# A four-layer graph network on 8 cores: new order of the opening loads, shorter hold, new engine orders and PSUM homes

### What does this kernel compute?

```python
def reference(x, adj, nodemask, ...):          # x, adj: (128, 128, 128)
    h = relu(layernorm(x))
    x = x + L0(h)     # relu(concat([h, (adj / (adj.sum(-1) + 1e-8)) @ h]) @ weight + bias)
    h = relu(layernorm(x))
    x = x + L1(h)     # 5 times: m = h @ weight[l]; agg = (adj != 0).T @ m; h = gru_cell(agg, h)
    h = relu(layernorm(x))
    x = x + L2(h)     # xn = layernorm(h) * gamma + beta; L = I - s_out * adj * s_in
                      # softplus(xn @ W_self + (L @ xn) @ W_neigh)
    h = relu(layernorm(x))
    x = x + L3(h)     # relu(((1 + eps) * h + adj @ h) @ W1 + b1) @ W2 + b2
    return x
```

### Which lines change?

The second x is loaded directly behind the first, once two fillers have run, and not five; the fold, hh, L0 and column packs follow. A new wait, second_wave, holds all other loads until L0's weights have landed: adjT0, x2, x3, the other adjT, the adj, and last the late pack. TensorE runs 24 more fillers after the start in place of 18, and a pair of fillers in the tail is gone. The written orders of all four compute engines are changed throughout (the opening of each is shown), some turns on SyncE swap, and nearly every use of a PSUM bank has another bank. No computation is added or removed beyond the fillers.

```diff
-BANK_OF = dict(l0_turn="Z H I R".split(),
-               l0_products="Z T Z J".split(),
-               l0_owns="T R H J".split(),
-               l0_sum="I Q H T".split(),
-               message_n="I I T I J I J T J T X I J I X T I T I T".split(),
-               out_turn="J X J R".split(),
-               lap_turn="R J X I".split(),
-               l2_turn="X Q H X Q".split(),
-               l2_products="R Q Q Z T".split(),
-               l2_sum="J Q J Z X".split(),
-               mix="R R J Q Q".split(),
-               hide0="J T Z H I".split(),
-               hide1="H Q H R I".split(),
-               project="H R X J Q".split(),
+BANK_OF = dict(l0_turn="T H H H".split(),
+               l0_products="Z I J I".split(),
+               l0_owns="Q H I T".split(),
+               l0_sum="R R H T".split(),
+               message_n="I I T I J I T I T I J X J I T I J X X Z".split(),
+               out_turn="X J J I".split(),
+               lap_turn="R X J T".split(),
+               l2_turn="T Q H J Q".split(),
+               l2_products="I T R T Z".split(),
+               l2_sum="Q I R X Z".split(),
+               mix="R Z J J Z".split(),
+               hide0="Z T X T Q".split(),
+               hide1="T I Q H J".split(),
+               project="H I I R H".split(),
                fold="J X X J X".split(),
-               add_rows="Q Z H I".split())
+               add_rows="I Z T Q".split())
...
+            def second_wave():
+
+                sp.wait_ge(l0_loaded, 16)
+
...
-            load_x(0); pace_loads(); load_fold(); load_hh(); load_x(1); load_l0(); load_columns(); load_x(2); load_adjT(0)
-            load_x(3); load_late(); load_adjT(1); load_adjT(2); load_adjT(3); load_adj(0); load_adj(1); load_adj(2)
-            load_adj(3); turn_high(2); turn_low(2); turn_high(4); turn_low(4); turn_high(5); turn_low(5); turn_high(7)
-            turn_low(7); turn_high(8); turn_low(8); turn_high(9); turn_low(9); turn_high(10); turn_low(10); turn_high(11)
-            turn_low(11); turn_high(12); turn_low(12); turn_low(13); turn_high(13); turn_low(14); turn_high(14)
-            turn_high(15); turn_low(15); turn_high(16); turn_low(16); turn_high(17); turn_low(17); turn_high(18)
...
+            load_x(0); pace_loads(); load_x(1); load_fold(); load_hh(); load_l0(); load_columns(); second_wave()
+            load_adjT(0); load_x(2); load_x(3); load_adjT(1); load_adjT(2); load_adjT(3); load_adj(0); load_adj(1)
+            load_adj(2); load_adj(3); load_late(); turn_high(2); turn_low(2); turn_high(4); turn_low(4); turn_high(5)
+            turn_low(5); turn_high(7); turn_low(7); turn_high(8); turn_low(8); turn_high(9); turn_low(9); turn_high(10)
+            turn_low(10); turn_low(11); turn_high(11); turn_high(12); turn_low(12); turn_high(13); turn_low(13)
+            turn_high(14); turn_low(14); turn_high(15); turn_low(15); turn_low(16); turn_high(16); turn_high(17)
...
-            identity(); root0(0); root0(1); add_bias(0); root0(2); root0(3); add_bias(1); root1(0); add_bias(2)
...
+            identity(); root0(0); root0(1); add_bias(0); root0(2); add_bias(1); root0(3); root1(0); add_bias(2)
             node_low(0); root1(1); state_low(0); node_low(1); root1(2); state_low(1); keep(0); add_bias(3); state_low(2)
...
-            constants(); statistics0(0); variance0(0); extreme_of_fold(); extreme_of_hh(); statistics0(1); variance0(1)
-            peak_of_row(); bound_of_folds(); peak_of_all(); scales(); scales_bounded(); scales_inverted(); statistics0(2)
-            scales_set(); variance0(2); sum_rows(0); scales_last(); invert_rows(0); statistics0(3); variance0(3)
-            gather(0); scale_mask(); close0(0); statistics1(0); sum_rows(1); invert_rows(1); variance1(0); split_low(0)
-            split_low(1); gather(1); close0(1); statistics1(1); nonzero(0); variance1(1); sum_rows(2); sum_rows(3)
-            column_sums(0); column_sums(1); column_sums(2); column_sums(3); invert_rows(2); invert_rows(3)
...
+            statistics0(0); constants(); variance0(0); statistics0(1); variance0(1); extreme_of_fold(); extreme_of_hh()
+            peak_of_row(); bound_of_folds(); peak_of_all(); column_sums(0); scales(); scales_bounded(); scales_inverted()
+            statistics0(2); scales_set(); scales_last(); variance0(2); statistics0(3); sum_rows(0); variance0(3)
+            invert_rows(0); gather(0); close0(0); statistics1(0); variance1(0); sum_rows(1); invert_rows(1); split_low(0)
+            gather(1); split_low(1); close0(1); sum_rows(2); nonzero(0); sum_rows(3); statistics1(1); column_sums(1)
+            variance1(1); column_sums(2); column_sums(3); invert_rows(2); aggregate_low(0); gather(2); close0(2)
...
-            first_table(); normal0(0); l0_rowsT(0); l0_own(0); normal0(1); l0_neigh(0); split_high(0); l0_rowsT(1)
-            normal0(2); l0_own(1); l0_neigh(1); l0_rowsT(2); split_high(1); normal0(3); l0_own(2); normal1(0)
-            node_high(0); l0_rowsT(3); l0_neigh(2); state_high(0); l0_neigh(3); aggregate_high(0); normal1(1)
-            node_high(1); gate_r(0); state_high(1); split_high(2); gate_z(0); gate_n(0); aggregate_high(1); l0_own(3)
-            state_high(2); normal1(2); gate_r(1); node_high(2); state_high(3); gate_z(1); aggregate_high(2); gate_n(1)
...
+            first_table(); normal0(0); normal0(1); l0_rowsT(0); l0_rowsT(1); l0_own(0); l0_neigh(0); split_high(0)
+            l0_own(1); split_high(1); normal0(2); l0_neigh(1); l0_rowsT(2); normal0(3); l0_own(2); normal1(0)
+            node_high(0); l0_rowsT(3); l0_neigh(2); state_high(0); aggregate_high(0); l0_neigh(3); normal1(1)
+            node_high(1); l0_own(3); split_high(2); gate_r(0); state_high(1); gate_z(0); gate_n(0); aggregate_high(1)
+            state_high(2); normal1(2); gate_r(1); node_high(2); gate_z(1); state_high(3); aggregate_high(2); gate_n(1)
...
-                warm("T", 5).then_inc(first_fillers, 1)
+                warm("T", 2).then_inc(first_fillers, 1)
...
-            start_fillers(); warm("T", 18); fold(0); fold(1); l0_turn(0); row_of_extremes(); l0_owns(0); spread_peak()
-            l0_products(0); add_rows(0); l0_turn(1); l0_sum(0); l0_owns(1); l0_products(1); l0_turn(2); add_rows(1)
-            l0_sum(1); l0_owns(2); l0_products(2); add_rows(2); l0_turn(3); add_rows(3); transposes(0); l0_products(3)
-            aggregate(0); l0_sum(2); l0_owns(3); state_r(0); message_r(0); transposes(1); state_h(0); state_z(0)
-            message_z(0); message_n(0); l0_sum(3); aggregate(1); state_h(1); fold(2); state_r(1); fold(3); message_r(1)
...
+            start_fillers(); warm("T", 24); fold(0); l0_turn(0); fold(1); row_of_extremes(); l0_turn(1); l0_owns(0)
+            spread_peak(); l0_products(0); l0_owns(1); add_rows(0); l0_sum(0); l0_products(1); add_rows(1); l0_turn(2)
+            l0_sum(1); l0_owns(2); add_rows(2); l0_turn(3); add_rows(3); l0_products(2); transposes(0); l0_products(3)
+            aggregate(0); l0_sum(2); l0_owns(3); message_n(0); state_r(0); message_r(0); state_h(0); transposes(1)
+            state_z(0); message_z(0); aggregate(1); l0_sum(3); state_h(1); fold(2); fold(3); state_r(1); message_r(1)
...
```

More of the change, by code:

```diff
@@ L247, in turn_low @@
                 sp.dma_start_transpose(graphs(node_lo[g][:]), state_lo[g][:]).then_inc(lo_turned[g], 16)
-            load_x(0); pace_loads(); load_fold(); load_hh(); load_x(1); load_l0(); load_columns(); load_x(2); load_adjT(0)
-            load_x(3); load_late(); load_adjT(1); load_adjT(2); load_adjT(3); load_adj(0); load_adj(1); load_adj(2)
-            load_adj(3); turn_high(2); turn_low(2); turn_high(4); turn_low(4); turn_high(5); turn_low(5); turn_high(7)
-            turn_low(7); turn_high(8); turn_low(8); turn_high(9); turn_low(9); turn_high(10); turn_low(10); turn_high(11)
-            turn_low(11); turn_high(12); turn_low(12); turn_low(13); turn_high(13); turn_low(14); turn_high(14)
-            turn_high(15); turn_low(15); turn_high(16); turn_low(16); turn_high(17); turn_low(17); turn_high(18)
-            turn_low(18); turn_high(19); turn_low(19)
+            load_x(0); pace_loads(); load_x(1); load_fold(); load_hh(); load_l0(); load_columns(); second_wave()
[4 more added lines that the diff above has]
+            turn_high(14); turn_low(14); turn_high(15); turn_low(15); turn_low(16); turn_high(16); turn_high(17)
+            turn_low(17); turn_high(18); turn_low(18); turn_high(19); turn_low(19)
             for p, part in enumerate(PIECES):
@@ L333, in node_low @@
                 nc.gpsimd.tensor_tensor(node_lo[g][:], across(rows, GROUPS[g]), node_hi[g][:], ALU.subtract).then_inc(node_ready, 1)
-            identity(); root0(0); root0(1); add_bias(0); root0(2); root0(3); add_bias(1); root1(0); add_bias(2)
+            identity(); root0(0); root0(1); add_bias(0); root0(2); add_bias(1); root0(3); root1(0); add_bias(2)
             node_low(0); root1(1); state_low(0); node_low(1); root1(2); state_low(1); keep(0); add_bias(3); state_low(2)
```

(107 more changed lines are left out.)

### What does the profiler show before the change?

The page is one execution under the profiler, slowest core; times in us unless marked ns, Lnnn a source line. Parts: engine busy times, 40 slices in busy tenths (PEclk is TensorE's granted clock), DMA queues, the critical chain, the costliest instruction groups (busy, mean ns, idle before and its releaser), DMA issues.

```text
span 167.7 us, 3169 instructions; the slowest of 8 cores (163.5 to 167.7 us)
## 1 busy us (share of the span) xinstructions
PE 157.1 (94%) x1024; PEld 103.7 (62%) x1024; DVE 131.2 (78%) x424; ACT 122.2 (73%) x219; POOL 100.0 (60%) x107
## 2 busy tenths in 40 slices
PE   7869999989899989999999999999999998999992
PEld 2339999755354545555545445545664687989992
DVE  1284689988978796887697789998999999967422
ACT  3316689977989877778676868659979996787630
POOL 1216356659485895999964996757624831578200
PEclk9996599999999999999999999999999999999999
DMA  2899800000403303323414204131111000001103
GB/s 63 209 181 332 295 8 0 0 2 0 67 0 63 65 4 63 63 60 67 67 36 90 45 21 103 22 65 31 31 38 31 0 4 2 0 0 66 63 0 125
DMA packets 20591, 9.97 MB, mean 59 GB/s; under 512 B 17888, under 2 KB 18400, under 8 KB 20576
## 3 DMA queue, kind: packets, MB, share of 16 engines
q1 hardware_dynamic: 20576, 9.78, 24.3%
HBM read 4.54 MB, written 1.05 MB: 33 GB/s over the span
## 4 chain that ended last, share of the span: by engine, by line
PE 46%; DVE 15%; ACT 11%; issue 4%; DMA 2%; SPq 1%; POOL 1%; DVEq 0%
PE ps_Z L881 3%; PE ps_Z L883 3%; PE ps_Z L882 3%; PE ps_R L881 3%; PE ps_R L883 3%; PE ps_R L882 3%; DVE rgate L483 3%; ACT hid L721 2%; DMA node_lo<-state_lo 2%; PE ps_H L881 2%; PE ps_Q L901 2%; PE ps_H L882 2%; PE ps_H L883 2%; DVE ps_I L496 2%; DVE ps_I L490 2%
## 5 line engine op out<-in xcount | busy, mean ns | idle before, releaser
L274 POOL TENSOR_TENSOR norm_rstd<-norm_var,minus_half 128x4 f32<-128x4 f32 (+1 forms) x18 | 17.5, 971 | 29.7 <-DVE norm_var L360 19.8
L300 POOL TENSOR_TENSOR state_lo<-state,state_hi 128x512 f16<-128x512 f32 x20 | 23.2, 1159 | 12.5 <-ACT state_hi L694 12.0
L305 POOL TENSOR_TENSOR kept<-zgate,state 128x512 f32<-128x512 f32 x20 | 25.5, 1280 | 5.0 <-ACT zgate L709 4.8
L646 ACT ACTIVATE rows<-x,norm_shift,norm_rstd 128x128 f32<-128x128 f32 x48 | 19.8, 487 | 5.4 <-POOL norm_shift L277 5.4
L483 DVE SCALAR_TENSOR_TENSOR rgate<-ps_H,bhn,rgate 128x512 f32<-128x512 f32 x20 | 14.9, 746 | 5.9 <-ACT rgate L703 5.6
L709 ACT ACTIVATE zgate<-ps_Z,brz,gscale 128x512 f32<-128x512 f32 x20 | 15.5, 776 | 4.9 <-PE ps_Z L883 4.5
L703 ACT ACTIVATE rgate<-ps_R,brz,gscale 128x512 f32<-128x512 f32 x20 | 15.4, 771 | 4.4 <-PE ps_R L883 4.2
L477 DVE TENSOR_TENSOR agg_lo<-ps_Q,agg_hi 128x512 f16<-128x512 f32 x20 | 13.6, 682 | 2.3 <-ACT agg_hi L698 2.3
L694 ACT ACTIVATE state_hi<-state 128x512 f16<-128x512 f32 x16 | 10.0, 628 | 4.3 <-DVE state L502 4.3
L698 ACT ACTIVATE agg_hi<-ps_Q 128x512 f16<-128x512 f32 x20 | 11.9, 595 | 1.7 <-PE ps_Q L902 1.5
L350 DVE BATCH_NORM_STATS2 norm_stats<-x 128x6 f32<-128x128 f32 x48 | 10.5, 279 | 3.3 <-DMA x<-x_in 3.1
(11 more groups left out here) (314 smaller groups left out, 470.0 us busy)
## 6 DMA issues: line engine op xcount, KB each, us to landing
x<-x_in SPq DMA_DIRECT2D x4, 256.0 KB, 6.9
adjT<-adjT_in SPq DMA_DIRECT2D x4, 256.0 KB, 8.4
adj<-adj_in SPq DMA_DIRECT2D x4, 256.0 KB, 8.0
out<-hid SPq DMA_DIRECT2D x3, 256.0 KB, 2.5
fold_pack<-fold_in SPq DMA_DIRECT2D x1, 512.0 KB, 5.0
late_pack<-late_in SPq DMA_DIRECT2D x1, 448.0 KB, 9.6
node_hi<-state_hi SPq DMA_TRANSPOSE x16, 2.5
node_lo<-state_lo SPq DMA_TRANSPOSE x16, 2.5
```

Source lines behind the costliest of these rows:

```text
L274: nc.gpsimd.tensor_tensor(at(n.rstd, part), at(n.var, part), at(minus_half, part), ALU.pow)\
L300: nc.gpsimd.tensor_tensor(state_lo[g][:], state[g][:], state_hi[g][:], ALU.subtract).then_inc(state_ready, 1)
L305: nc.gpsimd.tensor_tensor(kept[g][:], zgate[g][:], state[g][:], ALU.mult).then_inc(kept_done, 1)
L646: last = nc.scalar.activation(of(rows, b), of(x, b), ACT.Relu, bias=n.shift[:, b:b + 1], scale=n.rstd[:, b:b + 1])
```

### How long did it take before?

| what | value |
|---|---|
| measured time, median of 3 | 171.76 us |
| profiled execution, its own time | 169.62 us |
| its span on the slowest core (core 3) | 167.7 us |
| spans of the 8 cores | 163.5 to 167.7 us |
| TensorE busy | 157.1 us (94%) |
| VectorE, ScalarE, GpSimd busy | 131.2, 122.2, 100.0 us |
| mean granted TensorE clock by core | 0.980 to 1.000 |

### What did the forecast say?

TensorE was taken to bind the kernel from its first steps on, after an opening waiting for loads. About 1.5 us from the earlier start plus 0.5 from the clock, less 0.5 for late adjT0 and worse-fitting steps: 171.76 to 170.3 us, range 168.2 to 172.6.

### Faster or slower?

Slower: a run takes 3.9% more time than it did.

The changed kernel took 176.21 us (median of 4) against 171.54 us for the kernel before on the same chip. The ratio is 1.0387, with a 95% interval of 1.0328 to 1.0445: it is slower by 3.9%.

The account below looks back on a forecast made before the run.

Parts of the forecast that it names:

- three fewer bring all issues about 1.4 us forward: Opening: the hold, cut from five fillers to two, ends sooner; L0's pack issued near 3.3 us instead of 4.73.
- the early second x fills the gap before L0's products: Opening: second x lands about 4 us earlier, so its group's transposes and own-products run while TensorE starves.
- the gain of 1.5 us: Opening: about 1.5 us from the earlier start, as L0's pack lands at 10.5 to 11 us, not 12.39.
- The second x itself: Opening: the second x, used at 10.63 us before the change, was to land about 4 us earlier.
- The way to the other side: Opening: adjT0 lands at 16.5 us or later, TensorE starves, its clock falls; about 172.8 us; slower overall had chance 0.25.
- The clock: TensorE from 15 to 20 us: denser work ahead saves part of up to 2.5 us; 0.5 us counted.
- the stretch at 0.50: TensorE's granted clock of 0.50 from 15 to 20 us in the kernel before, 5 us of work at 1.2 GHz.
- the middle and tail: Long middle, TensorE busy 106.77 of 110 us: new orders and PSUM homes have about 3 us to win, taken as worth nothing.

### Why was the prediction wrong?

The prediction was 170.3 us, faster by 1.5; the time was 176.2, ratio 1.0387, outside the range of 168.2 to 172.6.

- **Main cause, missed: VectorE's new order.** It computes the statistics of the first x ahead of its constants, and the constants hold the filler tile. VectorE works in order, so the tile is written at 4.98 us, when the first x has landed and been reduced, where it was written at 0.84. TensorE's fillers wait for the tile, SyncE's hold waits for two fillers, and every later load waits for the hold. Putting the constants back first, with everything else of the change kept, gave 1.002 of the kernel before (0.9962 to 1.0078). Making this swap alone in the kernel before gave 1.0403. That one line was in the diff and decided the outcome. On the strict order of such an engine: the Trainium skill, "TensorE: Matmul & The Clock Gate", section "Architectural detail: the array is 16× 32×32, not 1× 128×128", calls the queues of ScalarE and VectorE strict FIFO; the trace agrees, with a memset that depends on nothing starting at 4.98 us behind statistics that waited until 3.85 for a load.
- **The step that failed: "three fewer bring all issues about 1.4 us forward."** It counted the length of the hold and took its start as fixed. The length was sized well: with the constants put back first, L0's pack was issued at 3.44 us for 4.73, 1.3 sooner. But in the changed kernel the hold, 1.05 us for two fillers, began at 5.20 us for 1.06. The fold's issue moved back 3.25 us (3.40 to 6.65) and L0's pack 2.86 (4.73 to 7.59). The first L0 product came 4.6 us later (12.39 to 17.02) instead of 1.4 to 1.9 sooner.
- **A second step failed by itself: that the early second x fills the gap before L0's products.** Its transposes were to run while TensorE starves. The new order of TensorE has them ahead of the first L0 product, so the product waits for them: in the changed kernel L0's pack had landed by 14.28 us and the product ran at 17.02, where on the slowest core of before it started as the pack landed. With the constants put back first the pack had landed by 9.5 to 12.6 us, about as forecast (10.5 to 11), but the product ran 2.5 to 3.1 us behind it, at 12.1 to 15.4 (10.5 to 13.5 before). So even with the loads early, the gain of 1.5 us did not come (1.002). That this order is what cost the gain is read from the traces; no run put it back.
- **The second x itself** was to be used about 4 us before 10.63 us; in the changed kernel it was used at 11.92. With the constants first it was used between 7.0 and 10.3 us, depending on the core (9.2 to 11.0 before), so even there the gain stayed under the 4 us.
- **The way to the other side named the right wait and the wrong victim.** It feared that adjT0, held behind L0's weights, would land at 16.5 us or later and leave TensorE without work. It landed that late (VectorE waited for it until 17.48), but TensorE still had L0 products until 20.28. What mattered among the held loads was the third and fourth x. VectorE has their statistics ahead of the row sums of the first group, the fourth landed at 22.84 us, and so a bank that TensorE needed came free at 24.1. Taking out only the wait that holds these loads brought the ratio from 1.0387 to 1.0185, about 3.5 us. With the constants first the same removal moved it from 1.002 to 0.9985, which the intervals don't tell apart. So part of the loss with late loads comes through this wait; by the ratios it costs more then than with early loads.
- **The clock gave nothing back.** Half a microsecond was to come from the stretch at 0.50. On the slowest core the stretch came again, from 25 to 30 us, behind five microseconds in which TensorE was busy 3.18; from its first row sums to its first aggregation it needed 12.1 us (23.97 to 36.08), and the slowest core of before 12.6 (17.09 to 29.71). Among the cores of this execution, the three whose clock was 0.50 to 0.53 from 25 to 30 us needed 11.8 to 12.1, and the four at 1.00 needed 9.3 to 9.6.
- **Right: the middle and tail.** The new orders and PSUM homes were taken as worth nothing. From the first aggregation to the end the median core needs 137.8 us, and needed 138.2.
- **Late loads, not late fillers.** With the constants first and 19 more fillers, which ended at 13.43 us as the changed kernel's did at 13.82, the ratio was 1.0071: fillers that keep TensorE that long cost little when the loads are early. With the hold taken away and the constants left late, cores whose fillers started at 5.2 to 5.7 us as in the changed kernel reached the first aggregation at 28.9 to 29.8 us, against up to 36.1. The whole kernel went to 1.020 only, with an interval (1.0059 to 1.0343) that overlaps the changed kernel's: the first x itself landed late on three cores.

What stays open: what the wait before the held loads costs with the constants first (the ratios are not clear of noise, while the medians of all executions, 172.44 us with it and 169.72 without, lean to a price); why the swap alone cost 6.9 us when it moved the loads by 4.1; and why cores of one execution differ by 3 us in the landing of the same load.

### What carries over to other kernels?

In a reordered program look first at the instructions with no inputs that others wait for (a memset that feeds fillers, a hold, a semaphore): one place behind a load in an in-order engine, they inherit that load's landing, and so does everything they release. When a wait is shortened, find what starts it before crediting its length. And before loads are held back, read each engine's written order for what stands behind the first use of each: a late input blocks work that doesn't need it. The same holds for work moved ahead to fill a gap: if its input isn't there by then, what stands behind it starts later.

### What did the runs show of the hardware that was not expected?

- A load that is issued first isn't always safe from those behind it. The first x, 256 KB, landed 3.1 us after its issue on the slowest core of the changed kernel (at most 3.9 on all eight) when nothing followed for over 5 us. With the hold taken out and five loads following at once, it took 6.1 to 6.3 us on three cores, and 3.1 to 3.7 on the other five. In the kernel before, where the next load was issued at 3.40 us, it took 4.6 and 6.6 us on two cores. Which cores are hit is not explained.
- The first fillers run at half pace while the granted clock reads 1.00. In the changed kernel their weight loads on core 2 come at 5.60, 6.03 and 6.46 us, 0.43 us apart, and in the window from 5 to 10 us TensorE ran 12 fillers in 4.80 us with the clock column at 1.00; later ones take half of that (11 in 2.26 us from 11.07 on). The Trainium skill, "TensorE: Matmul & The Clock Gate", section "Wait — 56ns, not 53.3ns?", gives 426.7 ns from start to start for 512 columns at 1.2 GHz and 215.7 ns warm; the trace agrees with both, so the pace of the matmuls tells the level here where the column doesn't. This pace lasts from 5.2 to 11.1 us in the changed kernel and lasted from 1.1 to 4.0 before.
